# Attention with a stage bias on one core: the first batch's scores worked chunk by chunk over four banks, and two more tiles' scores ahead of the first values

**Profiler page.** How to read it: one execution, slowest core, us unless ns; L and a number is a source line. 1 busy time by engine, 2 the same in 40 slices (tenths; PEclk the granted TensorE clock), 3 DMA queues, 4 the chain that set the end, 5 groups by cost and what they waited for, 6 DMA issues and landing times.

```text
span 712.9 us, 11763 instructions
## 1 busy us (share of the span) xinstructions
PE 705.1 (99%) x3085; PEld 581.0 (81%) x3085; DVE 525.4 (74%) x905; ACT 367.6 (52%) x771; POOL 336.3 (47%) x261
## 2 busy tenths in 40 slices
PE   9899999999999999999999999999999999999998
PEld 6688888888888888888888888888888888888886
DVE  5888677767777777777777677777777776768775
ACT  5466455545544554555455455545544554556441
POOL 4475544454444355444444544554444445355520
PEclk9999999999999999999999999999999999999999
DMA  7999999999999999999999999999999999999934
GB/s 259 307 354 359 311 286 300 309 298 284 311 303 306 306 312 312 286 310 293 292 313 295 292 297 297 326 306 286 303 303 315 286 298 283 276 310 315 299 99 169
DMA packets 115959, 209.69 MB, mean 294 GB/s; under 512 B 12898, under 2 KB 78434, under 8 KB 99816
## 3 DMA queue, kind: packets, MB, share of 16 engines
q1 hardware_dynamic: 115944, 209.52, 95.9%
HBM read 142.36 MB, written 33.55 MB: 247 GB/s over the span
## 4 chain that ended last, share of the span: by engine, by line
PE 95%; DVE 0%; issue 0%; DVEq 0%
PE ps_o L572 48%; PE ps_s L572 47%; DVE k_lo L436 0%; DVE o_sb L486 0%; DVE q_lo L436 0%; DVEq L135 0%
## 5 line engine op out<-in xcount | busy, mean ns | idle before, releaser
L297 POOL TENSOR_TENSOR v_lo<-v_sb,v_hi 128x512 fp32r<-128x512 f32 x128 | 170.1, 1330 | 236.3 <-ACT v_hi L353 236.2
L368 ACT ACTIVATE p_sb<-ps_s,negmax 128x512 f32<-128x512 f32 x128 | 88.0, 688 | 311.3 <-DVE negmax L458 311.3
L290 POOL TENSOR_TENSOR q_sb<-q_sb,bias 128x512 f32<-128x512 f32 x126 | 169.4, 1346 | 111.9 <-DMA q_sb<-in_x_t 108.5
L458 DVE TENSOR_REDUCE negmax<-ps_s 128x1 f32<-128x512 f32 x128 | 88.4, 691 | 141.9 <-PE ps_s L572 141.9
L572 PE MATMUL ps_o<-v_hi,pT_hi 128*128 128x512 f32 x512 | 137.1, 389 | 2.6 <-ACT pT_hi L361 2.6
L572 PE MATMUL ps_s<-k_hi,q_lo 128*128 128x512 f32 x512 | 138.0, 391 | 0.7 <-DVE q_lo L436 0.7
L572 PE MATMUL ps_s<-k_hi,q_hi 128*128 128x512 f32 x512 | 138.0, 391 | 0.0
L572 PE MATMUL ps_s<-k_lo,q_hi 128*128 128x512 f32 x512 | 136.9, 389 | 0.0
L572 PE MATMUL ps_o<-v_lo,pT_hi 128*128 128x512 f32 x512 | 136.9, 389 | 0.0
L572 PE MATMUL ps_o<-v_hi,pT_lo 128*128 128x512 f32 x512 | 136.8, 389 | 0.0
L572 PEld LDWEIGHTS ps_o<-v_hi,pT_hi 128*128 128x128 f32 x512 | 95.9, 188 | 23.2 <-ACT pT_hi L361 3.0
(11 more groups left out here) (31 smaller groups left out, 301.2 us busy)
## 6 DMA issues: line engine op xcount, KB each, us to landing
v_sb<-in_fside SPq DMA_DIRECT2D x32, 1024.0 KB, 8.9
pb_sb<-p_sb SPq DMA_DIRECT2D x512, 64.0 KB, 5.3
x_sb<-in_x SPq DMA_DIRECT2D x32, 1024.0 KB, 8.3
out<-o_sb SPq DMA_DIRECT2D x128, 256.0 KB, 8.6
k_sb<-in_fside_t SPq DMA_DIRECT2D x31, 1024.0 KB, 9.0
q_sb<-in_x_t SPq DMA_DIRECT2D x31, 1024.0 KB, 9.1
bias<-in_embed_rows SPq DMA_DIRECT2D x31, 256.0 KB, 7.5
q_sb<-in_x_first SPq DMA_DIRECT2D x4, 256.0 KB, 4.6
```

The lines of the kernel that those rows point to most:

```text
L290: pool.tensor_tensor(tile, tile, rows, ALU.add).then_inc(q_ready, 1)
L297: pool.tensor_tensor(v_lo[:, half, n, :], v_sb[:, half, n, :], v_hi[:, half, n, :].bitcast(F32), ALU.subtract).then_inc(vlo_done, 1)
L368: act.activation(p_sb[:, c % 4, :], ps_s[c % 4][:, :], ACT.Exp, bias=negmax[:, c % 4:c % 4 + 1], accum_out=rowsum[:, c % 4:c % 4 + 1]).the ...
L458: dve.reduce_max(negmax[:, c % 4:c % 4 + 1], ps_s[c % 4][:, :], axis=AX.X, negate=True).then_inc(max_done, 1)
```

**Old kernel.**

| what | value |
|---|---|
| time, median of 3 runs | 715.87 us (714.42 to 716.33) |
| profiled execution, its own time | 714.77 us |
| its span in the trace | 712.9 us |
| TensorE (PE) busy | 705.1 us, 99% of the span |
| VectorE (DVE) busy | 525.4 us, 74% |
| ScalarE (ACT) busy | 367.6 us, 52% |
| GpSimd (POOL) busy | 336.3 us, 47% |
| chain that ended last, share of PE | 95% |
| moved by DMA | 209.69 MB, mean 294 GB/s |

**Computes.**

```python
# x, f: (32, 512, 512) float32; stage: (32,) int32 in 0..5; braak_embed: (6, 512) float32
bias = braak_embed[stage][..., None]          # one value per row of a batch, the same in each column
q = x + bias
attn = jnp.einsum('bsd,btd->bst', q, f)
attn = jax.nn.softmax(attn, axis=-1)
out = x + jnp.einsum('bst,btd->bsd', attn, f)
```

**Modification.** Batch 0's queries are loaded by chunk of the contraction, all four tiles of a chunk at once, in turn with the keys' chunks. Its biases come from one matmul of 128 rows into one bank, for which the table's tile is cleared to 128 partitions. The first four tiles' scores are worked chunk by chunk over four banks, batch 0's low parts of keys all on POOL. The scores of tiles 4 and 5 stand ahead of the values of tile 0, and the orders of all engines and of the loads are rewritten up to where the common steps begin.

```diff
-FIRST_Q = 2
-POOL_K = 2
+FIRST_Q = 4
+FIRST_K = 4
 OPENING = 6
-OPENING_SP = 4
-OPENING_PE = 5
+OPENING_SP = 5
+OPENING_PE = 8
...
-    embed_sb = sb("embed_sb", [STAGES, S])
-    stage_i = sb("stage_i", [STAGES, B], I32)
+    embed_sb = sb("embed_sb", [P, S])
+    stage_i = sb("stage_i", [P, B], I32)
...
-    ps_bias0 = ps_o[0]
-    ps_bias = ps_pT[0]
+    ps_bias = ps_o[0]
+    q_first = q_sb[:, 0, :, :, :].rearrange("p j n s -> p j (n s)")
...
-            sp.dma_start(stage_i[:, :], stage.rearrange("(n b) -> n b", n=1).broadcast_to([STAGES, B])
+            def load_first_keys(n):
+                sp.dma_start(k_sb[:, 0, n, :], f_first[n, :, :]).then_inc(first_k_loaded[n], 16)
+            def load_first_queries(n):
+                sp.dma_start(q_first[:, n, :], x_first[n, :, :]).then_inc(first_q_loaded[n], 16)
+            load_first_keys(0)
+            sp.dma_start(stage_i[:, :], stage.rearrange("(n b) -> n b", n=1).broadcast_to([P, B])
                          ).then_inc(stage_loaded, 16)
-            sp.dma_start(embed_sb[:, :], embed).then_inc(embed_loaded, 16)
-            sp.dma_start(q_sb[:, 0, 0, :, :], x_first[0, :, :, :]).then_inc(first_q_loaded[0], 16)
-            for n in range(C):
-                sp.dma_start(k_sb[:, 0, n, :], f_first[n, :, :]).then_inc(first_k_loaded[n], 16)
-            for j in range(1, C):
-                sp.dma_start(q_sb[:, 0, j, :, :], x_first[j, :, :, :]).then_inc(first_q_loaded[j], 16)
+            sp.wait_ge(embed_cleared, 1)
+            sp.dma_start(embed_sb[:STAGES, :], embed).then_inc(embed_loaded, 16)
+            load_first_queries(0)
+            for n in range(1, C):
+                load_first_keys(n)
+                load_first_queries(n)
+            load(sp, k_sb[:, 1, :, :], f_t, 1, 0, k_loaded[1])
+            sp.dma_start(q_sb[:, 1, 0, :, :], x_t[1, :, 0, :, :]).then_inc(second_q_loaded, 16)
+            sp.wait_ge(stage_ready, 1)
+            load_bias(0, 1)
             load(sp, v_sb[:, 0, :, :], f_p, 0, 0, v_loaded[0])
-            load(sp, k_sb[:, 1, :, :], f_t, 1, 0, k_loaded[1])
+            sp.dma_start(q_sb[:, 1, 1:, :, :].rearrange("p j n s -> p j (n s)"), x_t_rows[1, :, 1:, :]
+                         ).then_inc(q_loaded[1], 16)
             sp.wait_ge(exp_done, 1)
             move_probabilities(0, 0)
-            load(sp, q_sb[:, 1, :, :, :].rearrange("p j n s -> p j (n s)"), x_t_rows, 1, 0, q_loaded[1])
-            sp.wait_ge(stage_ready, 1)
-            load_bias(0, 1)
             sp.wait_ge(exp_done, 2)
             move_probabilities(0, 1)
...
+            sp.wait_ge(pool_klo_done, C)
+            load(sp, k_sb[:, 0, :, :], f_t, 2, 0, k_loaded[0])
             sp.wait_ge(qlo_done, C)
             load(sp, q_sb[:, 0, :, :, :].rearrange("p j n s -> p j (n s)"), x_t_rows, 2, 0, q_loaded[0])
-            sp.wait_ge(q_ready, C - FIRST_Q)
             load_bias(0, 2)
-            sp.wait_ge(pool_klo_done, 1)
-            sp.wait_ge(klo_done, C - 1)
-            load(sp, k_sb[:, 0, :, :], f_t, 2, 0, k_loaded[0])
+            sp.wait_ge(pT_done, 1)
+            sp.wait_ge(exp_done, 5)
+            move_probabilities(0, 4)
             sp.wait_ge(vlo_done, C)
             load(sp, v_sb[:, 0, :, :], f_p, 2, 0, v_loaded[0])
+            sp.wait_ge(out_done, 1)
+            store(0, 0)
+            sp.wait_ge(klo_done, 2 * C - FIRST_K)
+            load_batch(0, 4)
...
-            pool.wait_ge(khi_done, POOL_K + 1)
-            pool.tensor_tensor(k_lo[:, 0, POOL_K, :], k_sb[:, 0, POOL_K, :], k_hi[:, 0, POOL_K, :].bitcast(F32),
-                               ALU.subtract).then_inc(pool_klo_done, 1)
-            add_bias(0, 2)
-            add_bias(0, 3)
+            def low_first_keys(n):
+                pool.wait_ge(khi_done, n + 1)
+                pool.tensor_tensor(k_lo[:, 0, n, :], k_sb[:, 0, n, :], k_hi[:, 0, n, :].bitcast(F32), ALU.subtract
+                                   ).then_inc(pool_klo_done, 1)
             for n in range(C):
+                low_first_keys(n)
+            add_bias(0, 4)
+            low_values(0, 0)
+            add_bias(0, 5)
+            for n in range(1, C):
                 low_values(0, n)
-            for n in range(C, 2 * C):
-                add_bias(0, n)
+            add_bias(0, 6)
+            add_bias(0, 7)
             low_values(0, 4)
             low_values(0, 5)
...
-                if opening(m, c, FIRST_Q - 1):
-                    wait(act, first_q_ready, 0, 0, c + 1)
-                else:
-                    wait(act, q_ready, m, 8, c + 1 - FIRST_Q)
+                wait(act, q_ready, m, 8, c + 1 - FIRST_Q)
                 wait(act, scores_done, m, 8, c - 3)
                 act.activation(q_hi[:, c % 4, :, :], q_sb[:, c // C % 2, c % C, :, :], ACT.Copy).then_inc(qhi_done, 1)
+            def high_first_queries(n):
+                act.wait_ge(first_q_ready, n + 1)
+                act.activation(q_hi[:, :, n, :], q_first[:, n, :].rearrange("p (j s) -> p j s", j=C), ACT.Copy
+                               ).then_inc(qhi_done, 1)
...
-            high_keys(0, 0)
-            high_queries(0, 0)
-            high_keys(0, 1)
-            high_keys(0, 2)
-            high_keys(0, 3)
-            high_queries(0, 1)
-            act.wait_ge(bias_in_psum, 1)
-            act.activation(bias[:, 0, 2:, :], ps_bias[:, 2:, :], ACT.Copy).then_inc(bias_loaded[0], 16)
+            for n in range(C):
+                high_keys(0, n)
+                high_first_queries(n)
+            for n in range(C, 2 * C):
+                high_keys(0, n)
+            high_queries(0, 4)
+            high_values(0, 0)
             exponentials(0, 0)
-            high_queries(0, 2)
-            high_values(0, 0)
+            exponentials(0, 1)
+            exponentials(0, 2)
+            exponentials(0, 3)
             high_values(0, 1)
-            high_queries(0, 3)
-            exponentials(0, 1)
+            high_queries(0, 5)
             high_values(0, 2)
             high_values(0, 3)
-            high_keys(0, 4)
-            exponentials(0, 2)
             high_probabilities(0, 0)
-            high_keys(0, 5)
-            high_keys(0, 6)
-            exponentials(0, 3)
+            exponentials(0, 4)
             high_probabilities(0, 1)
-            high_keys(0, 7)
-            high_queries(0, 4)
-            high_queries(0, 5)
+            exponentials(0, 5)
             high_queries(0, 6)
+            high_queries(0, 7)
             high_probabilities(0, 2)
-            exponentials(0, 4)
-            high_queries(0, 7)
             high_values(0, 4)
             high_values(0, 5)
-            exponentials(0, 5)
             high_probabilities(0, 3)
-            high_values(0, 6)
             high_keys(0, 8)
             high_keys(0, 9)
             high_keys(0, 10)
             high_queries(0, 8)
+            high_values(0, 6)
...
-            def add_first_bias(c, rows):
-                dve.wait_ge(first_q_loaded[c], 16)
-                dve.tensor_tensor(q_sb[:, 0, c, :, :], q_sb[:, 0, c, :, :],
-                                  rows.rearrange("p (n s) -> p n s", n=1).broadcast_to([P, C, P]), ALU.add
-                                  ).then_inc(first_q_ready, 1)
+            def add_first_bias(n):
+                dve.wait_ge(first_q_loaded[n], 16)
+                dve.tensor_tensor(q_first[:, n, :], q_first[:, n, :], ps_bias[:, :], ALU.add).then_inc(first_q_ready, 1)
+            def low_first_queries(n):
+                dve.wait_ge(qhi_done, n + 1)
+                dve.tensor_tensor(q_lo[:, :, n, :], q_first[:, n, :].rearrange("p (j s) -> p j s", j=C),
+                                  q_hi[:, :, n, :].bitcast(F32), ALU.subtract).then_inc(qlo_done, 1)
...
+            dve.memset(embed_sb[:, :], 0.0).then_inc(embed_cleared, 1)
...
-            dve.wait_ge(bias0_in_psum, 1)
-            add_first_bias(0, ps_bias0[:, :P])
-            low_keys(0, 0)
-            low_queries(0, 0)
-            low_keys(0, 1)
             dve.wait_ge(bias_in_psum, 1)
-            add_first_bias(1, ps_bias[:, 1, :])
-            low_keys(0, 3)
-            low_queries(0, 1)
-            maximum(0, 0)
-            low_queries(0, 2)
-            maximum(0, 1)
-            low_queries(0, 3)
-            maximum(0, 2)
+            for n in range(C):
+                add_first_bias(n)
+                low_first_queries(n)
+            for n in range(C, 2 * C):
+                low_keys(0, n)
+            low_queries(0, 4)
+            for c in range(C):
+                maximum(0, c)
+            low_queries(0, 5)
+            inverse(0, 0)
             transpose_probabilities(0, 0)
-            low_keys(0, 4)
+            maximum(0, 4)
             low_probabilities(0, 0)
-            maximum(0, 3)
+            inverse(0, 1)
             transpose_probabilities(0, 1)
-            low_keys(0, 5)
+            maximum(0, 5)
             low_probabilities(0, 1)
-            low_keys(0, 6)
-            low_keys(0, 7)
```

(98 more changed lines are left out.)

**Effect.** Slower: a run takes 0.87% more time than it did.

The changed kernel takes 722.28 us (median of 4, 721.52 to 723.37) against 716.10 us in the same comparison; the ratio is 1.0087, 95% interval 1.0062 to 1.0113. The change costs 6.2 us by the medians, 4.4 to 8.1 by the interval. Its profiled execution took 723.37 us, with a span of 721.5 us (before: 714.77 and 712.9).

A forecast was written before the change was run, and what follows sets the result against it. The prediction took TensorE to bound the kernel outside its opening. Of 5.5 us lost in the opening it subtracted 0.7 for a later start and 1.4 for new waits, gaining 3.4 us: 712.5 us, range 710.6 to 715.4.

The forecast's parts named there:

- Outside its opening the kernel is bound by TensorE: From 80 to 700 us: TensorE is busy throughout and starts 2737 products, 0.2265 us each.
- Only the opening can give time: Opening, 7.44 to 45.55 us: takes 38.1 us where 32.6 would do, so 5.5 us are lost.
- The change takes all three away.: Opening: the change removes losses of 1.36 us, about 2.7 us and 0.8 us, within 5.5 us lost.
- The 2.7 us: Opening, ahead of the second values: about 2.7 us lost, which the change takes away.
- The supply chunk by chunk: First four tiles: one chunk feeds twelve products, 2.72 us; POOL, the slowest supplier, needs 1.28 us, so supply is hidden.
- The 1.36 us of the first tile: First tile, 7.44 to 11.52 us: products wait for their chunks, losing 1.36 us.
- 0.7 us lost: Start of the kernel: wider bias product and later inputs put the first product at about 8.1 us instead of 7.44.
- 1.4 us for new waits: Opening: 1.4 us allowed for new waits on batch 1 and 2 loads and probability moves, DMA share being 0.97 already.
- The forecast's strongest contrary case: Opening: probability moves queue behind loads, first values wait 4 to 5 us, sixth and seventh tiles' queries come late; 716.5 us.

**Why the prediction was wrong.**

Forecast were 712.5 us (710.6 to 715.4) and a gain of 3.4 us; measured 722.28 us, 6.2 us slower than before. A slower kernel had been given a chance of 0.08.

**The main cause.** The change delays the first exponential from 12.4 to 22.4 us, and the one DMA queue waits for it in order before it issues further loads. From 20 to 25 us the DMA engines moved 13 GB/s. Then the moves of four tiles' probabilities between partitions, 16 DMAs, come due together, and issuing them with two loads between takes until 35.4 us. So 2 MB of batch 2's keys and queries stood in front of the moves of tile 4's probabilities and of batch 2's bias, and TensorE waited 4.8 us ahead of tile 4's product with the values and then worked 5.25 us at a granted clock of 0.50, losing another 2.5 us. With the keys and queries cut to 16 KB each and nothing else changed, the wait fell to 1.9 us and the kernel took 717.5 us; with batch 1's values and batch 0's residual issued early besides, and the old start, the wait and the half clock behind it were gone and it took 713.5 us, below the 716.05 us of the kernel before, which does load the 2 MB. How the loss divides between the queue's wait and the time to issue the 16 moves is open: no run issued them from a second queue.

**"Outside its opening the kernel is bound by TensorE", and "Only the opening can give time".** Right: the steady part has 2735 products in 620 us against 2737.

**"The change takes all three away."** The three were 1.36 us in the first tile, 2.7 us ahead of the second tile's values and 0.8 us (0.95 by the rows) inside the fifth tile. The 2.7 us were taken away as forecast; 1.0 us came instead, mostly a wait for the first exponential, since tile 4 needs tile 0's bank. The supply chunk by chunk was judged rightly: from 13.14 to 21.98 us the products start 0.23 us apart without a gap. The 1.36 us of the first tile were misread: its products do not wait for chunks, the first seven start about 0.43 us apart where 0.2265 is the pace of later, and the first four of the changed kernel start 0.46 us apart (1.19 us lost in the first twelve). No order of work was needed to change that: with only two later loads moved the first twelve lost 0.11 us, and with only a later part of ScalarE's order altered 0.09, each in one trace. What sets its length is open. The Trainium skill, "TensorE: Matmul & The Clock Gate", "What's actually happening", calls the throttled state the default, which activity ends; the spacing agrees, while the granted clock column shows 1.00 there. The 0.95 us inside the fifth tile became 0.96 us around tiles 4 and 5.

**"0.7 us lost" by a later start.** The term was mis-sized by four: 2.70 us. The stages, from which the bias is selected, were converted at 4.58 us, not 2.09, partly because they stood behind 256 KB of keys (0.89 us less when issued first) and partly because they went to 128 partitions (1.40 us less with 6). The conversion took 0.89 us instead of 0.17 while POOL worked beside it, and the bias product 2.05 us where the first tile's share had been ready after 0.79.

**"1.4 us for new waits."** This is the step that failed most: 4.8 us of wait and 2.5 us of half clock. From a DMA share of 0.97 I had taken the DMA engines for full and the loads and moves for hardly shifted. The 0.97 is the share from 80 to 700 us; from 10 to 20 us the kernel before had 0.80 and 0.73, and the changed one had 0.04 from 20 to 25 us. The engines are full only if something is issued: I did not follow which loads stand behind a wait for an exponential, though the diff shows the queue's order and I had put that exponential's tile later myself. The half clock was no term of the sum. The forecast's strongest contrary case had the right kind of cause, moves queued behind loads, but placed it at the first values, whose moves found an empty queue and landed in 2.1 to 2.3 us each; it struck tile 4. Its 716.5 us were also too low by 6.

**The sum** said that of 5.5 us lost in the opening all would be won, less 0.7 for the start and 1.4 for waits. With rows of the changed kernel, it is 5.5 - 2.7 - 11.2 = -8.4 us for the profiled execution, 11.2 being all that is lost between the first product and 59.4 us.

**What to carry to other kernels.**

When an opening is reordered so that a result comes later, list every DMA that stands in the queue behind a wait for that result, and ask when each will now be issued and what stands in front of it; four moves of 64 KB behind 2 MB took 6.5 to 7.7 us each to land here, against 3.1 to 3.7 with 32 KB in place of the 2 MB, and moving the large loads forward only moved the wait to the next small transfer behind them (4.8 us ahead of tile 4's values became 4.9 us ahead of tile 2's). Count the time to issue as well: 16 moves took 11.4 us of the one queue. Price a stall of TensorE with the half clock that can follow it, 2.5 us on a wait of 4.8 and 1.7 us on a wait of 1.8. And before slow first products are put down to waits, look at their spacing.

**What the runs showed of the hardware.**

- **A short wait can cost a half clock, and a longer one none.** After 1.83 us of wait (two loads issued early) the granted clock was still 1.00 in the microsecond in which TensorE resumed and 0.54 and 0.50 in the next two; after 1.86 us (the 2 MB taken away) it was 1.00 and then 0.84 and 0.50. After 3.15 us (ScalarE's order altered) and after 2.56 us in the kernel before it stayed at 1.00. Behind the five longer waits, 3.52 to 5.12 us, it stood at 0.50. At 0.50, the lower of its two levels (1.2 GHz), twelve products took 5.25 us instead of 2.72. Among these four shorter waits the length does not decide it.
- **The slow start of TensorE varies.** Its first products start 0.43 to 0.46 us apart and later ones 0.2265, with the granted clock given as 1.00 throughout; the first twelve lost between 0.09 and 1.46 us in ten traces, and 0.09, 0.11 and 1.19 in three kernels that have these products and all that feeds them in common.
- **Moves behind loads.** Moves of 64 KB of probabilities took 2.1 to 2.3 us to land with nothing in front of them, 6.5 to 7.7 us behind 2 MB, and 6.9 to 8.7 us behind 2.25 MB. The Trainium skill, "DMA: Bandwidth & Descriptors", "Queues, rings and completion order", says that each DMA engine consumes descriptors in ring order; these numbers agree with it.
- **VectorE beside POOL.** The same conversion of 128x32 took 0.89 us while POOL's subtraction of 1.26 us ran (4.17 to 5.43 us), and 0.18 us with the stages issued first, where POOL was idle. No run was made to isolate it.
